# A graph-attention and mixture-of-experts kernel: a last expert unrolled with its output blocks reordered, the last block sent in two halves, and the first one-hot rows and low parts resequenced

### What is the reference?

```python
x = x + gnn(layernorm(x), edge_index, W, b_w, a, b_a)   # x: 625 x 512, 10000 edges
# gnn: h = nodes @ W + b_w; per edge w = exp(leaky_relu(s_dst[dst] + s_src[src] + b_a));
#      out[dst] = sum(w * h[src]) / sum(w)
x = x + ffn(layernorm(x), rw, rb, w1, b1, w2, b2)
# ffn: 8 experts, each h = gelu(x @ w1[e] + b1[e]) (512 -> 2048), y = h @ w2[e] + b2[e] (2048 -> 512);
#      out = sum over e of y * leaf_probability[e], the probabilities from a tree of sigmoids
```

### What does the change do?

In the last pair the order of two of the seven products is swapped, the rest of its hidden values are formed in three half-tile pieces, and its ten output pieces are ordered so that a block ends after every second piece. TensorE's last expert is written out after the loop. The last block is added and sent in two halves of 256 columns. In the front one more one-hot row of step 1 goes from VectorE to ScalarE, one negated table is dropped and the other is made later, ScalarE's function table is loaded ahead, and three low parts of the transposed rows are made before the fourth low part of the graph weights, for which the graph product now waits piece by piece. Declarations of semaphores and of the dropped tile are left out here.

```diff
--- before.py
+++ after.py
...
 GROUPS = (7, 7, 6)
-ACT_ROWS = (1, 1, 2, 2, 2, 1, 1, 0, 0) + (1,) + (2,) * 9 + (1,)
+ACT_ROWS = (1, 2, 2, 2, 2, 1, 1, 0, 0) + (1,) + (2,) * 9 + (1,)
 WARM_UP = 9
...
 
+        COLUMN_HALVES = (slice(0, D // 2), slice(D // 2, D))
+        LAST_PARTS = ((1, slice(HW, NT)), (1, slice(0, HW)), (0, slice(HW, NT)))
         w1_v = w1.rearrange("e (k p) n -> e p k n", p=P)
...
             load_w2(E - 1, QP - 1)
-            for b in range(NB):
+            for b in range(NB - 1):
                 sp.wait_ge(y_added, NB * E + b + 1)
                 sp.dma_start(out[b * TB:b * TB + WIDE, :], acc[0:WIDE, b, :]).then_inc(out_written, 16)
-            sp.wait_ge(out_written, 32 * NB)
+            for n in range(2):
+                sp.wait_ge(y_added, NB * E + NB + n)
+                sp.dma_start(out[(NB - 1) * TB:(NB - 1) * TB + WIDE, COLUMN_HALVES[n]],
+                             acc[0:WIDE, NB - 1, COLUMN_HALVES[n]]).then_inc(out_written, 16)
+            sp.wait_ge(out_written, 32 * (NB + 1))
 
...
                         act.activation(distance[:, n % 2, :], iota_src[:, 0:OW], ACT.Abs,
-                                       bias=dst_lo_neg[:, col]).then_inc(distance_ready, 1)
+                                       bias=dst_lo[:, col], scale=-1.0).then_inc(distance_ready, 1)
                         act.wait_ge(distance_ready, n + 1)
+                        if n == 0:
+                            act.wait_ge(slopes_ready, 1)
                         act.activation(oh_dst[:, i % OH_STEPS * STEP + c, :], distance[:, n % 2, :], ACT.Relu,
...
             act.wait_ge(iota_ready, 1)
+            act.activation(distance[:, 0, 0:1], iota_src[:, 0:1], ACT.Abs).then_inc(tables_ready, 1)
+            act.wait_ge(tables_ready, 1)
             act.wait_ge(keys_ready, 1)
...
                 output_weights_hi(e, q)
+                if last:
+                    for part, (tile, cols) in enumerate(LAST_PARTS):
+                        act.wait_ge((c22_ready, c12_ready, c21_ready)[part], done)
+                        act.wait_ge(h_ready, pair if tile else pair - 1)
+                        act.activation(g[:, tile, cols], (z_b[:, HW:NT], z_b[:, 0:HW], z21[:])[part], ACT.Gelu,
+                                       bias=b1_now[:, 2 * q + tile:2 * q + tile + 1]).then_inc(last_gelu_done, 1)
+                        act.wait_ge(last_gelu_done, part + 1)
+                        act.activation(h_hi[q % 2][:, tile, cols], g[:, tile, cols], ACT.Copy).then_inc(last_h_hi_ready, 1)
+                    return
                 act.wait_ge(c21_ready, done)
...
                 step(E - 1, q, last=q == QP - 1)
-            tile_b(E - 1, QP - 1)
-            for b in range(NB):
+            for b in range(NB - 1):
                 act.wait_ge(y_added, NB * E + b + 1)
                 act.dma_start(out[b * TB + WIDE:(b + 1) * TB, :], acc[WIDE:TB, b, :]).then_inc(out_written, 16)
+            for n in range(2):
+                act.wait_ge(y_added, NB * E + NB + n)
+                act.dma_start(out[N - TB + WIDE:N, COLUMN_HALVES[n]], acc[WIDE:TB, NB - 1, COLUMN_HALVES[n]]).then_inc(out_written, 16)
 
...
                                       ALU.is_equal, ALU.mult).then_inc(oh_ready, 1)
+                    if i == 0 and c == 0:
+                        dve.tensor_scalar(dst_val_neg[:], dst_val[:], -1.0, None, ALU.mult).then_inc(slopes_ready, 1)
 
...
             landed()
-            dve.tensor_scalar(dst_val[:], upper[:], FIELD - 1.0, 1.0, ALU.mult, ALU.add).then_inc(dve_seq, 1)
-            landed()
+            dve.tensor_scalar(dst_val[:], upper[:], FIELD - 1.0, 1.0, ALU.mult, ALU.add).then_inc(keys_ready, 1)
+            dve.wait_ge(keys_ready, 1)
             dve.wait_ge(dve_seq, seq[0])
-            dve.tensor_scalar(dst_lo_neg[:], dst_lo[:], -1.0, None, ALU.mult)
-            dve.tensor_scalar(dst_val_neg[:], dst_val[:], -1.0, None, ALU.mult).then_inc(keys_ready, 1)
             dve.wait_ge(iota_ready, 1)
...
             one_hot_step(7)
-            for k in range(DK):
+            for k in range(3):
                 graph_weight_lo(k)
             for b in range(3):
                 transposed_lo(b)
+            graph_weight_lo(3)
             one_hot_step(8)
...
 
+            def last_hidden_lo(q, part):
+                tile, cols = LAST_PARTS[part]
+                dve.wait_ge(last_h_hi_ready, part + 1)
+                dve.tensor_tensor(h_lo[q % 2][:, tile, cols], g[:, tile, cols],
+                                  h_hi[q % 2][:, tile, cols].bitcast(F32), ALU.subtract).then_inc(last_h_ready, 1)
+
             def step(e, q, last=False):
...
                 output_weights_lo(e, q)
+                if last:
+                    last_hidden_lo(q, 0)
+                    dve.wait_ge(p_done[3], done)
+                    dve.tensor_tensor(z_b[:, 0:HW], u2[:], r_ps[:, 1, 0:HW], ALU.add).then_inc(c12_ready, 1)
+                    add_bias(e, NB - 1)
+                    last_hidden_lo(q, 1)
+                    dve.wait_ge(p_done[4], done)
+                    dve.tensor_tensor(z21[:], u2[:], r_ps[:, 2, 0:HW], ALU.add).then_inc(c21_ready, 1)
+                    last_hidden_lo(q, 2)
+                    return
                 if q == 0:
...
                 step(E - 1, q, last=q == QP - 1)
-            hidden_lo(E - 1, QP - 1, 2)
-            for b in range(NB):
+            for b in range(NB - 1):
                 add_output(E - 1, b)
+            dve.wait_ge(y_done, E * NB)
+            for cols in COLUMN_HALVES:
+                dve.scalar_tensor_tensor(acc[:, NB - 1, cols], y_ps[0:TB, NB - 1, cols], leaf[:, NB - 1, E - 1:E],
+                                         acc[:, NB - 1, cols], ALU.mult, ALU.add).then_inc(y_added, 1)
 
...
 
-                if b == 0:
-                    pe.wait_ge(wg_ready, DK)
-
                 if b < 3:
                     pe.wait_ge(xt_ready, b + 3)
                 else:
                     pe.wait_ge(hg_ready, b - 2)
                 for k in range(DK):
+                    if b == 0:
+                        pe.wait_ge(wg_ready, k + 1)
                     cols = slice(b * TB, (b + 1) * TB)
...
 
-            def step(e, q):
+            def step(e, q, last=False):
                 first = isinstance(e, int) and e == 0 and q == CLASSIC
...
                 outputs(5, 6)
+                if last:
+                    pe.wait_ge(c22_ready, done)
+                    strassen(3, q)
+                    outputs(7, 8)
+                    pe.wait_ge(u3_ready, done)
+                    strassen(4, q)
+                    outputs(9)
+                    return
                 pe.wait_ge(u3_ready, done)
                 strassen(4, q)
                 outputs(7, 8)
                 pe.wait_ge(c22_ready, done)
                 strassen(3, q)
                 outputs(9)
+
+            def last_outputs(e, q):
+                s = q % 2
+                pe.wait_ge(w2_ready, e * QP + q)
+                pe.wait_ge(h_ready, e * (3 * QP) + 3 * q + 1)
+                for t, b in ((0, 0), (1, 0), (0, 1), (1, 1), (1, 2), (0, 2), (1, 3), (0, 3), (1, 4), (0, 4)):
+                    ends = t == (1 if b < 2 else 0)
+                    if (t, b) == (1, 0):
+                        pe.wait_ge(last_h_ready, 2)
+                    elif (t, b) == (0, 2):
+                        pe.wait_ge(last_h_ready, 3)
+                    cols = slice(b * TB, (b + 1) * TB)
+                    m = product(y_ps[0:TB, b, :], (h_hi[s][:, t, cols], h_lo[s][:, t, cols]),
+                                (w2_hi[s][:, t, :], w2_lo[s][:, t, :]), False, ends)
+                    if ends:
+                        m.then_inc(y_done, 1)
 
...
                 step(0, q)
-            with pe.Fori(1, E) as e:
+            with pe.Fori(1, E - 1) as e:
                 for q in range(QP):
                     step(e, q)
-            for t, b in ((0, 0), (0, 1), (0, 2), (0, 3), (1, 0), (0, 4), (1, 1), (1, 2), (1, 3), (1, 4)):
-                output(E - 1, QP - 1, t, b)
+            for q in range(QP):
+                step(E - 1, q, last=q == QP - 1)
+            last_outputs(E - 1, QP - 1)
 ```

More of the change, by code:

```diff
@@ L137, in gnn_ffn_kernel @@
             dst_val = sb(gnn, "dst_val", [TB, EC])
-            dst_lo_neg = sb(gnn, "dst_lo_neg", [TB, EC])
             dst_val_neg = sb(gnn, "dst_val_neg", [TB, EC])
@@ L204, in gnn_ffn_kernel @@
         dn_added = sem("dn_added")
+        tables_ready = sem("tables_ready")
+        slopes_ready = sem("slopes_ready")
         keys_ready = sem("keys_ready")
@@ L253, in gnn_ffn_kernel @@
         h_ready = sem("h_ready")
+        last_gelu_done = sem("last_gelu_done")
+        last_h_hi_ready = sem("last_h_hi_ready")
+        last_h_ready = sem("last_h_ready")
         l2_done = sem("l2_done")
```

### Where does the old version spend its time?

The page is one execution under the profiler, slowest core; times in us unless marked ns, Lnnn a source line. Parts: engine busy times, 40 slices in busy tenths (PEclk is TensorE's granted clock), DMA queues, the critical chain, the costliest instruction groups (busy, mean ns, idle before and its releaser), DMA issues.

```text
span 944.5 us, 15028 instructions
## 1 busy us (share of the span) xinstructions
PE 937.8 (99%) x5315; PEld 842.5 (89%) x5315; DVE 702.7 (74%) x1320; ACT 501.4 (53%) x841; POOL 8.2 (1%) x28
## 2 busy tenths in 40 slices
PE   9999999999999999999999999999999999999998
PEld 8899988888888888888888888888888888888886
DVE  8998777777677867777677867776777767786674
ACT  7774754554555555545555455455555554555542
POOL 1000100000000000000000000000000000000000
PEclk9999999999999999999999999999999999999999
DMA  6200273222232222222122322222222222223301
GB/s 170 59 1 1 68 166 101 69 73 84 90 90 76 76 70 89 89 87 68 67 89 89 89 68 72 82 89 89 79 74 69 89 89 88 67 68 88 89 23 55
DMA packets 54386, 74.06 MB, mean 78 GB/s; under 512 B 2816, under 2 KB 35712, under 8 KB 54233
## 3 DMA queue, kind: packets, MB, share of 16 engines
q1 hardware_dynamic: 54308, 73.65, 26.5%
q10 hardware_dynamic: 50, 0.05, 0.0%
HBM read 72.41 MB, written 1.28 MB: 78 GB/s over the span
## 4 chain that ended last, share of the span: by engine, by line
PE 94%; DVE 4%; DMA 1%; issue 0%; ACT 0%; SPq 0%; DVEq 0%
PE y_ps L1095 16%; PE y_ps L1096 16%; PE y_ps L1097 16%; PE r_ps L1095 14%; PE r_ps L1096 14%; PE r_ps L1097 14%; PE y_ps L1112 2%; DMA acc<-in_x 1%; DVE oh_src L695 1%; PE y_ps L1206 1%; DVE oh_dst L699 1%; DVE count L722 0%; PE r_ps L1106 0%; DVE stats L781 0%; DVE acc L997 0%
## 5 line engine op out<-in xcount | busy, mean ns | idle before, releaser
L1095 PE MATMUL y_ps<-w_hi,h_hi 128*125 128x512 f32 x640 | 252.8, 395 | 0.0
L1096 PE MATMUL y_ps<-w_lo,h_hi 128*125 128x512 f32 x640 | 251.8, 394 | 0.0
L1097 PE MATMUL y_ps<-w_hi,h_lo 128*125 128x512 f32 x640 | 251.1, 392 | 0.0
L950 DVE TENSOR_TENSOR h_lo<-g,h_hi 128x314 fp32r<-128x314 f32 (+1 forms) x192 | 114.2, 595 | 142.3 <-ACT h_hi L547 142.3
L1097 PEld LDWEIGHTS y_ps<-w_hi,h_lo 128*125 128x125 f32 x640 | 118.5, 185 | 30.2
L1095 PEld LDWEIGHTS y_ps<-w_hi,h_hi 128*125 128x125 f32 x640 | 118.9, 186 | 9.3
L1096 PEld LDWEIGHTS y_ps<-w_lo,h_hi 128*125 128x125 f32 x640 | 118.9, 186 | 8.9
L1095 PE MATMUL r_ps<-s_hi,wt_hi 128*128 128x314 f32 x372 | 114.5, 308 | 0.0
L1096 PE MATMUL r_ps<-s_lo,wt_hi 128*128 128x314 f32 x372 | 114.4, 307 | 0.0
L1097 PE MATMUL r_ps<-s_hi,wt_lo 128*128 128x314 f32 x372 | 114.1, 307 | 0.0
L580 ACT ACTIVATE wt_hi<-t_raw 128x1024 fp32r<-128x1024 f32 x62 | 65.8, 1061 | 87.7 <-DVE t_raw L973 87.7
(11 more groups left out here) (182 smaller groups left out, 1593.2 us busy)
## 6 DMA issues: line engine op xcount, KB each, us to landing
w_raw<-in_w SPq DMA_DIRECT2D x128, 512.0 KB, 3.6
b_all<-in_b SPq DMA_DIRECT2D x1, 1920.0 KB
acc<-in_x SPq DMA_DIRECT2D x1, 1200.0 KB
out_x<-acc SPq DMA_DIRECT2D x5, 240.0 KB
xt_raw<-in_w_gnn SPq DMA_DIRECT2D x1, 1024.0 KB, 12.0
xn<-in_a_vec SPq DMA_DIRECT2D x2, 240.0 KB
xn<-in_b_w SPq DMA_DIRECT2D x1, 240.0 KB
b_all<-in_b SPq DMA_DIRECT2D x1, 80.0 KB
```

The costliest lines, as they stand in the source:

```text
L950: dve.tensor_tensor(h_lo[q % 2][:, tile, cols], g[:, tile, cols], h_hi[q % 2][:, tile, cols].bitcast(F32), ALU.subtract).then_inc(h_ready, 1)
L1095: pe.matmul(out_ap, lhs[0], rhs[0], start=start, stop=False, skip_group_check=onto)
L1096: pe.matmul(out_ap, lhs[0], rhs[1], start=False, stop=False, skip_group_check=onto)
L1097: return pe.matmul(out_ap, lhs[1], rhs[0], start=False, stop=stop, skip_group_check=onto)
```

### What were the times without the change?

| what | value |
|---|---|
| time, median of 3 | 946.08 us |
| the profiled execution's own time / its span | 946.26 us / 944.5 us |
| TensorE matmul busy | 937.8 us, 99% |
| VectorE busy | 702.7 us, 74% |
| ScalarE busy | 501.4 us, 53% |
| the chain that ended last | PE 94%, DVE 4%, DMA 1% |
| granted TensorE clock, mean | 0.999 of full speed |

### Did it help?

The kernel needs nearly the same time, 0.18% less.

The changed kernel takes 944.50 us (median of 20 runs, 944.13 to 945.01) against 946.10 us before (20 runs, 945.95 to 946.74): a ratio of 0.9982 with a 95% interval of 0.9976 to 0.9989, 1.6 us faster.

What follows compares the result with a forecast made beforehand. The prediction took TensorE to bound the kernel, busy for 937.8 of 944.5 us. Gains of 0.6 us in the front and 0.7 us at the end summed to 1.3 us, 946.08 to 944.8 us, range 944.0 to 945.8.

Steps and rivals of the forecast that it cites:

- The front's moved weight part: Front: making the fourth low part of the graph weights behind the rows' low parts starts the graph product 0.6 us sooner.
- The front's one-hot row and small table operations: Front: shedding these speeds VectorE only up to 12.00 us, where x lands just then; worth nothing.
- Carried to the end whole: Between front and end: TensorE and, after 62 us, VectorE are chained without visible slack, so 0.6 us reaches the end.
- The end: Behind the last matmul: blocks sent 1.4 us apart nearly empty the queue and the last half has half the bytes; 0.7 us.
- The straight-code risk: TensorE's last expert, straight code: instruction stalls of some 0.5 us in each of eight steps, 948.8 us; chance of slower 0.03.

### Why was the prediction right, and where one step failed?

The predicted time was 944.8 us, 1.3 us below the one before; 944.5 us was measured, 1.6 us below. The main cause is two separate savings of about the same size. In the front, TensorE's first graph product starts 0.93 us sooner (28.08 to 27.15 us), because VectorE makes the low parts of the rows that it needs 1.05 us sooner (from 25.05 instead of 26.10 us). At the end, the stretch behind the start of the last matmul falls from 4.79 to 3.80 us, because the output transfers no longer queue up: the DMA engines, at 0.96 to 0.99 of their time from 940.5 to 942.0 us before, are at 0.46 to 0.85 from 939.0 to 941.0 us, when the last block is sent. With only the end changed the kernel took 945.31 us, with only the front 945.33 us, beside 946.17 us before: 0.86 and 0.84 us. The forecast was short on both sides, by a front part that it held for worthless and by the size of the end's term.

- **The front's moved weight part: right.** Making the rows' three low parts ahead of the fourth weight part was priced at a quarter of 2.48 us, 0.6 us. With that part alone in the front, the row parts started at 25.50 instead of 26.10 us and the graph product at 27.40 instead of 28.08 us.
- **The front's one-hot row and small table operations: wrong.** The prediction wrote them off, since VectorE "must take in x, which lands just then", at 12.00 us. With these alone in the front the graph product started at 27.51 us, 0.57 us sooner. The step that failed was to take one trace's landing for a fixed limit. By the semaphore records of seven traces x lands anywhere from 11.16 to 11.98 us, and the kernel before had waited for it for only about 0.2 us: its last two rows started at 11.24 and the statistics 0.76 us later, where the traces without such a wait show 0.58 us. From the arrival of the edges to the statistics VectorE needed 8.53 us (3.51 to 12.04) with the old rows and 8.15 us (3.43 to 11.58) with the new ones, no wait in either: 0.38 us is what the rows and tables are worth when x is in time. The other 0.2 of the 0.57 us is that wait, which the one execution had and the other had not. The medians leave somewhat less, 0.2 to 0.3 us: both front parts gain 0.84 us, the moved weight part with the two halves of the last block 0.55 us (0.03 of it behind the last matmul), and the rows and tables with the new block order 0.81 us (0.63 of it behind the last matmul). What the row, the tables and ScalarE's function table give each was not run apart.
- **In the changed kernel's trace the two front savings don't add up in full.** The rows alone gave 0.57 us, the moved weight part alone 0.68 us, both together 0.93 us in the changed kernel and 1.08 us in the kernel with the front alone. In the changed kernel the row parts are done at 25.05 + 1.85 = 26.90 us, yet the graph product starts only at 27.15. Its chain of waits runs on TensorE from 1.56 us on: the eight transposes ahead of the graph product follow TensorE's own one-hot products, which now set the start in VectorE's place.
- **Carried to the end whole: right.** The prediction carried the gain of the front to the end without loss. The last matmul starts 0.91 us sooner for 0.93 us in the front, and from the start of the graph product to that of the last matmul all seven traces, the experiments' too, take 911.61 to 911.67 us.
- **The end: right in mechanism, a little too small.** Spreading the blocks and halving the last one was estimated at 0.7 us; 0.99 us was measured. Ordering the output pieces so that the blocks end 1.4 us apart, with the last block still sent whole, left a stretch of 4.16 us, 0.63 us less than before. The two halves brought another 0.36 us on top of that, but only 0.03 us behind the old order (4.76 us), where a half-sized transfer waits its turn behind whole ones. The Trainium skill, "DMA: Bandwidth & Descriptors", section "Queues, rings and completion order", says that each DMA engine consumes its descriptors in ring order; the 0.03 us agrees with that.
- **The straight-code risk: did not come.** The way named to a slower kernel was a stall of some 0.5 us in each step of the last expert, written out, 4 us in all. No trace shows such a stall: with the end alone changed, which has the written-out expert, the last matmul started at 939.73 us against 939.71 us.

### What carries over to other kernels?

A wait for a transfer that ends a fraction of a microsecond after the work ahead of it is no wall: the landing moved by 0.8 us between executions here, so work taken from ahead of it was worth something in most of them. How much can't be read from the one trace that shows the wait; several executions have to be compared. At the end of a kernel look first at whether the last transfers stand behind each other: spreading the blocks came first (0.63 us), and cutting the last one paid only after that (0.36 us against 0.03 us). Savings at two ends of a kernel that stays bound by one engine in between add up to within 0.1 us here (0.86 and 0.84 us alone, 1.6 us together).

### What was not expected of the hardware?

TensorE's first one-hot products run at very different pace in different executions. The window from 5.4 to 7.0 us, first of the changed kernel, then of the one with the front alone (busy us and number of matmuls of PE, then of PEld and the other engines, granted clock, DMA share, GB/s):

```profile
5.40:7.00 1.60, 1.60 (x7) 1.37 (x6) 1.60 (x7) 1.57 (x4) 0.00 (x0) 1.00 1.03 219
```

```profile
5.40:7.00 1.60, 1.60 (x11) 1.47 (x10) 1.60 (x7) 1.57 (x4) 0.00 (x0) 1.00 1.03 223
```

Seven matmuls against eleven with the same front. Within the changed kernel the pace doubles at 7 us (PE alone: busy us and matmuls, granted clock, DMA share, GB/s):

```profile
6.45:6.95 0.50, 0.50 (x3) 1.00 1.12 229
6.95:7.45 0.50, 0.50 (x6) 1.00 1.02 213
```

The single matmuls start 0.26 us apart at first and 0.13 us apart from then on. Six start at the slow pace in the changed kernel, three with the front alone, and one to seven over the seven traces. The 1.00 of the granted clock is no reading there: the clock records of the two traces begin only at 6.99 us and at 6.07 us, where the pace doubles, and a stretch without a record is printed as 1.00. The slow pace is half of the later one, so these matmuls ran at the lower of the clock's two levels. The changed kernel came to its transposes at 22.40 us, the other at 21.94 us:

```profile
22.40 1.44 PE L1151 MATMUL r_ps<-ident,xn 125*128 125x125 f32 x12
...
21.94 1.44 PE L1112 MATMUL r_ps<-ident,xn 125*128 125x125 f32 x12
```

Three more slow matmuls are 3 x 0.13 = 0.39 of these 0.46 us (an estimate from the spacings). The changed kernel, bound by TensorE in the front, is now open to this difference; whether it makes up the 0.9 us spread of its times was not tried. The Trainium skill, "TensorE: Matmul & The Clock Gate", section "The HAM clock gate", says that the array starts at half its rate until activity releases it, and that the number of slow matmuls differs from run to run. Both agree with the traces here: half the pace at first, and one to seven slow one-hot products.
